# The last batch's transposed xn2 in two PSUM banks, and another order of the tail's VectorE work

## The chip, the cores and the metric

The kernel runs on one core of one Trainium2 chip. The metric is the device time of one execution in microseconds, lower is better. A core has five instruction streams that meet only through semaphores: TensorE (PE, matmuls and transposes), VectorE (DVE), ScalarE (ACT), GpSimd (POOL) and SyncE (SP, which here issues the DMAs).

## The reference

The input x is 8 batches of 512 tokens of 128 features, all fp32. Each batch goes through an attention block and then a gated channel mix; the change is in the second one, for the last batch.

```python
h = layernorm(x) * (1 + ca) + sa
f = h @ W + b;  a = softmax(f f^T + distance_bias);  x = x + ga * (a @ f)
h = layernorm(x) * (1 + cb) + sb
h_prev = h shifted by one token (zeros ahead of the first)
xr = mu_r * h + (1 - mu_r) * h_prev;   xk = mu_k * h + (1 - mu_k) * h_prev
x = x + gb * sigmoid(xr @ W_r) * (square(relu(xk @ W_k)) @ W_v)
```

## The kernel before

The program is written out by hand, engine by engine, in one function; there is no planner. Each engine runs its own list in order and waits on counting semaphores. A loop over steps t = -1..7 (`STEPS`) overlaps the attention of batch t with the channel mix of the batches before it. Batches 0 to 6 are handled whole (128 x 512). Batch 7, which has no other work to overlap with, goes through the mix in two halves of 256 tokens (h = 0, 1), and this tail after the loop is what the change touches.

The eight PSUM banks are E[0..3], O[0..1], A and C; `F0` is the pair (A, C). In the tail the work is this:

- VectorE normalizes half h of batch 7 to xn2 (`normalize`, L504).
- TensorE transposes it into E[h] (`last_h2T`, two transposes of 128 x 128, recorded at L655).
- ScalarE makes u for k and then u for r, the previous token's share, both from E[h] (`previous_token`, L401).
- VectorE then makes xk (L514) and xr (L517) from E[h] and u (`mixed_tokens`). It waits for both u: ScalarE and VectorE never read one bank at the same time.
- TensorE multiplies xk by W_k into O[h] (`last_k`, L807); ScalarE makes relu (L363) and its square (L366); TensorE multiplies by the gated W_v into O[h] (`last_v`).
- TensorE multiplies xr by W_r into E[h] (`last_r`); ScalarE takes tanh (L373).
- VectorE multiplies both into last_gv (`gated_v`, L526), adds x into ys (L642), and SyncE stores 128 KB (L236).

Between these lies the rest of batch 6: its r and v products (`r_of`, `v_of`), its gv on VectorE (L526, 128 x 512), the sum ys on GpSimd (`add_mix`, L308) and the 256 KB store on SyncE (L233). Batch 6's v is in E[3], batch 5's v was in C.

The blocks r, v and the transposes are recorded at one line, that of the helper `each_block` (L655 for transposes, L657 for products). A product in fp32 stands in the trace as two matmuls, a transpose as one. `keep_warm(n)` (L650) issues n products of the identity with itself into bank C, which nobody reads; `WARM` says how many at each of eight places.

TensorE's order in the tail before is: k and r of batch 6, transposes of half 0, v of batch 6, one empty product, transposes of half 1, one empty product, k(0), r(0), one empty product, k(1), v(0), r(1), v(1).

Of the kernel before, what the change touches and what calls it, by code (L numbers as in the profile page):

```python
# [5 lines left out]
ALU = mybir.AluOpType  # L6
ACT = mybir.ActivationFunctionType
# [8 lines left out]
SCALE = 0.01  # L16
GATE_MIN = 0.25
LOWEST = -3.0e38
WARM = (3, 2, 0, 1, 1, 1, 0, 5)


def adaln_attention_channelmix_kernel(
# [22 lines left out]
    H = S // 2  # L45
# [3 lines left out]
    with ExitStack() as ctx:  # L49
        def sb(name, shape, dt=F32):  # L50
            return ctx.enter_context(nc.sbuf_tensor(name, shape, dt))

        def bank(name):
            return ctx.enter_context(nc.psum_tensor(name, [P, 512], F32))

        def sem(name):
            return ctx.enter_context(nc.semaphore(name))


        ident = sb("ident", [P, P])  # L60
# [6 lines left out]
        bias = sb("bias", [P, WIDE])  # L67
# [13 lines left out]
        modT = sb("modT", [P, B, 4])  # L81
# [30 lines left out]
        xn2 = sb("xn2", [P, NT, D])  # L112
        one_less = sb("one_less", [P, 2])
        now = sb("now", [P, 2, B])
        before = sb("before", [P, 2, B])
        u = sb("u", [P, B, 2, S + 1])
        xkT = sb("xkT", [P, S])
        xrT = sb("xrT", [P, S])
# [9 lines left out]
        E = [bank(f"scores{i}") for i in range(NT)]  # L128
# [26 lines left out]
            sem(n) for n in ("pe_shift", "act_exp", "pe_pv", "dve_rl", "dve_x1"))  # L155
        dve_st2, dve_mv2, dve_last_xn2, pool_ve2, pool_rstd2, pool_sh2 = (
            sem(n) for n in ("dve_st2", "dve_mv2", "dve_last_xn2", "pool_ve2", "pool_rstd2", "pool_sh2"))
        act_xn2, pe_h2T, act_u, dve_xk, dve_xr, pool_one_less, pool_mix = (
            sem(n) for n in ("act_xn2", "pe_h2T", "act_u", "dve_xk", "dve_xr", "pool_one_less", "pool_mix"))
        pe_k, act_relu, act_ka, pool_wv, pe_r, act_tanh, pe_v, dve_gv, pool_y, dve_y, stored = (  # L160
            sem(n) for n in ("pe_k", "act_relu", "act_ka", "pool_wv", "pe_r", "act_tanh", "pe_v",
                             "dve_gv", "pool_y", "dve_y", "stored"))

        def blk(j):
            return slice(j * P, (j + 1) * P)

        def blocks(h):
            return range(2 * h, 2 * h + 2)

        def half(h):  # L170
            return slice(h * H, (h + 1) * H)
# [9 lines left out]
        LAST = B - 1  # L181
# [12 lines left out]
        def v_bank(b):  # L194
            return k_bank(b)
# [4 lines left out]
        F0 = (A, C)  # L200
# [137 lines left out]
        def _(act):  # L338
# [58 lines left out]
            def previous_token(b, cols, src, n):  # L397

                act.wait_ge(pe_h2T, n + 1)
                for m in range(2):  # L400
                    act.activation(u[:, b, m, cols.start + 1:cols.stop + 1], src, ACT.Identity,  # L401
                                   scale=before[:, m, b:b + 1], bias=modT[:, b, 2:3]).then_inc(act_u, 1)
# [47 lines left out]
            for h in range(2):  # L450
                if h == 0:
                    tanh(LAST - 1, slice(0, S), r_bank(LAST - 1)[:])
                previous_token(LAST, half(h), E[h][:, 0:H], LAST + h)
            for h in range(2):
                squared_relu(LAST + h, half(h), O[h][:, 0:H])
                tanh(LAST + h, half(h), E[h][:, 0:H])
# [2 lines left out]
        def _(dve):  # L459
# [48 lines left out]
            def mixed_tokens(n, b, cols, src):  # L508

                if n == 0:  # L510
                    dve.wait_ge(pool_mix, 6)
                dve.wait_ge(act_u, 2 * (n + 1))
                at_least(dve, pe_k, min(n, LAST))
                dve.scalar_tensor_tensor(xkT[:, cols], src, now[:, 0, b:b + 1], u[:, b, 0, cols], ALU.mult,  # L514
                                         ALU.add).then_inc(dve_xk, 1)
                at_least(dve, pe_r, min(n, LAST))
                dve.scalar_tensor_tensor(xrT[:, cols], src, now[:, 1, b:b + 1], u[:, b, 1, cols], ALU.mult,  # L517
                                         ALU.add).then_inc(dve_xr, 1)

            def gated_v(n, cols, src):  # L520

                dve.wait_ge(pe_v, n + 1)
                dve.wait_ge(act_tanh, n + 1)
                if n < LAST:
                    at_least(dve, pool_y, n)
                dve.scalar_tensor_tensor((gv if n < LAST else last_gv)[:, cols],  # L526
                                         (th_r if n < LAST else last_th_r)[:, cols], 1.0, src, ALU.add, ALU.mult).then_inc(dve_gv, 1)
# [105 lines left out]

            normalize(xn2, LAST, 0, mv2, rstd2, pool_rstd2, 2 * LAST, dve_last_xn2)
            normalize(xn2, LAST, 1, mv2, rstd2, pool_rstd2, 2 * LAST + 1, dve_last_xn2)
            for h in range(2):
                mixed_tokens(LAST + h, LAST, half(h), E[h][:, 0:H])
            gated_v(LAST - 1, slice(0, S), v_bank(LAST - 1)[:])
            for h in range(2):
                gated_v(LAST + h, half(h), O[h][:, 0:H])  # L640
                dve.wait_ge(dve_gv, LAST + h + 1)
                dve.tensor_tensor(ys[:, LAST, 2 * h:2 * h + 2], xs[:, LAST, 2 * h:2 * h + 2],  # L642
                                  last_gv[:, half(h)].rearrange("p (j d) -> p j d", j=2), ALU.add).then_inc(dve_y, 1)

        @block.tensor
        def _(pe):
            def keep_warm(n):

                for _ in range(n):
                    pe.matmul(C[:, 0:P], ident[:], ident[:], start=True, stop=True)  # L650

            def each_block(js, dst, lhsT, rhs, done, transposed=False):
                for j in js:
                    if transposed:
                        mm = pe.transpose(dst(j), lhsT(j), rhs)  # L655
                    else:
                        mm = pe.matmul(dst(j), lhsT(j), rhs, start=True, stop=True)  # L657
                mm.then_inc(done, 1)


            pe.wait_ge(pool_ident, 2)
            keep_warm(WARM[0])
            pe.wait_ge(c_in, 16)
            pe.transpose(A[:, 0:B], c_sb[:], ident[0:B, 0:B]).then_inc(pe_cT, 1)
            keep_warm(WARM[1])
            wm6 = wm[:].rearrange("p (m d) -> p m d", m=6)
# [12 lines left out]
            each_block(blocks(0), lambda j: E[0][:, blk(j)], lambda j: xn[:, j], ident[:], pe_xnT, True)  # L679
            keep_warm(WARM[6])  # L680
            pe.wait_ge(dve_xn0, 2)
            each_block(blocks(1), lambda j: E[1][:, blk(j % 2)], lambda j: xn[:, j], ident[:], pe_xnT, True)
            pe.wait_ge(wa_in, 32)
            for h in range(2):
# [5 lines left out]
                      start=True, stop=True).then_inc(pe_gate, 1)  # L690
            keep_warm(WARM[2])

# [26 lines left out]
            for t in STEPS:  # L719
# [15 lines left out]
                if 0 <= t:  # L735
# [13 lines left out]
                    if t == 1:  # L749
                        keep_warm(WARM[7])  # L750
                    at_least(pe, dve_x1, NT * t)
# [49 lines left out]
            def last_h2T(h):  # L801
                pe.wait_ge(dve_last_xn2, h + 1)
                each_block(blocks(h), lambda j: E[h][:, blk(j % 2)], lambda j: xn2[:, j], ident[:], pe_h2T, True)

            def last_k(h):
                pe.wait_ge(dve_xk, LAST + h + 1)
# [12 lines left out]
            r_of(LAST - 1)  # L819
            last_h2T(0)  # L820
            v_of(LAST - 1)
            keep_warm(WARM[3])
            last_h2T(1)
            keep_warm(WARM[4])
            last_k(0)
            last_r(0)
            keep_warm(WARM[5])
            last_k(1)
            last_v(0)
            last_r(1)  # L830
# [27 lines left out]
```

## Time and profile before

| what | us |
|---|---|
| median of 3 runs | 123.49 |
| lowest and highest | 122.99, 123.51 |
| the profiled execution's own time | 122.54 |
| its span, first to last instruction | 120.7 |
| TensorE, VectorE, ScalarE, GpSimd busy | 110.4, 89.4, 84.3, 57.1 |
| end of the last VectorE instruction | 118.19 |

Busy times say how full an engine is over the whole span, not what sets the end. For a change in the last 10 us, the rows of that stretch by engine are what counts. Times in the rows count from the start of the span.

### The profile page before, as it was taken

The page shows a single profiled execution, that of the slowest core. Times are in us where ns is not written, and L with a number is a line of the kernel's source. Part 1 is how long each engine was busy: PE and PEld are TensorE (multiplying, and loading weights), DVE is VectorE, ACT ScalarE, POOL GpSimd, SP SyncE. Part 2 cuts the span into 40 slices and gives each one's busy share as a digit, 9 for nine tenths or more (in the row PEclk, how much of TensorE's full clock was granted, in tenths as well). Part 3 has the DMA queues.
Part 4 walks back from the last instruction along what each step waited for, and adds up shares of the span by engine and source line. Part 5 has one row for each costly group of instructions (what it writes and reads, how often), then busy time and mean ns, then how long its engine had stood idle before and what let it go on. Part 6 is the DMA issues. An engine that isn't in the chain of part 4 may idle for free.

```text
span 120.7 us, 2276 instructions
## 1 busy us (share of the span) xinstructions
PE 110.4 (91%) x694; PEld 88.5 (73%) x694; DVE 89.4 (74%) x328; ACT 84.3 (70%) x167; POOL 57.1 (47%) x128
## 2 busy tenths in 40 slices
PE   4989989979999999999999999999999997898980
PEld 4746759866977696859786878778787976696860
DVE  4776964993599839991999299946993499678691
ACT  4356589357977699669956996689776847734860
POOL 5514077714265187608680677248644175045240
PEclk9999999999999999999999999999999999999997
DMA  3770299400000002000300030001100300002006
GB/s 93 194 191 1 41 301 309 98 0 0 0 0 3 0 8 87 0 3 0 92 0 0 0 87 0 0 5 47 40 3 0 87 5 3 0 0 87 0 0 174
DMA packets 9964, 5.91 MB, mean 49 GB/s; under 512 B 849, under 2 KB 9697, under 8 KB 9953
## 3 DMA queue, kind: packets, MB, share of 16 engines
q1 hardware_dynamic: 9936, 5.78, 17.3%
q8 instruction: 5, 0.08, 0.3%
q14 instruction: 7, 0.05, 0.1%
q10 hardware_dynamic: 16, 0.00, 0.0%
HBM read 3.68 MB, written 2.11 MB: 48 GB/s over the span
## 4 chain that ended last, share of the span: by engine, by line
DVE 41%; PE 24%; ACT 19%; issue 10%; DMA 2%; SPq 1%; DVEq 0%; ACTq 0%
DVE scores L580 15%; ACT u L401 9%; ACT pT L358 8%; DVE xs L629 7%; PE pv L793 6%; DVE st L476 5%; PE bank_c L657 4%; DVE xrT L517 4%; PE scores L771 3%; DMA wm<-in_L_wmod_dram 2%; DVE mx L580 2%; DVE mv L482 1%; PE pv L760 1%; DVE nmx L589 1%; DVE nmx L591 1%
## 5 line engine op out<-in xcount | busy, mean ns | idle before, releaser
L343 ACT ACTIVATE xn<-xs,sh,rstd 128x128 f32<-128x128 f32 x56 | 24.0, 506 | 10.7 <-POOL sh L265 10.7
L793 PE MATMUL pv<-ftok,pT 128*128 128x129 f32 x256 | 30.0, 275 | 0.1
L793 PEld LDWEIGHTS pv<-ftok,pT 128*128 128x128 f32 x256 | 29.3, 191 | 0.8 <-issue 0.8
L580 DVE CUSTOM_DVE_ANT_0 scores<-scores,bias 128x512 f32<-128x512 f32 x32 | 21.2, 721 | 0.6 <-PE scores L731 0.6
L358 ACT ACTIVATE pT<-scores 128x512 f32<-128x512 f32 x32 | 16.5, 603 | 6.3 <-PE scores L771 6.3
L263 POOL TENSOR_TENSOR rstd<-ve,neg_half 128x2 f32<-128x2 f32 (+1 forms) x21 | 16.9, 806 | 1.8
L260 POOL TENSOR_SCALAR ve<-mv 128x2 f32<-128x2 f32 (+1 forms) x21 | 4.1, 193 | 26.6 <-DVE mv L482 26.0
L514 DVE SCALAR_TENSOR_TENSOR xkT<-bank_c,now,u 128x512 f32<-128x512 f32 x6 | 4.5, 750 | 16.3 <-ACT u L401 16.3
L476 DVE BATCH_NORM_STATS2 st<-xs 128x6 f32<-128x128 f32 x64 | 14.8, 282 | 1.3 <-DMA xs<-in_L_attn_x_dram 0.6
L725 PE MATMUL scores<-fT_hi 128*128 128x512 f32 x32 | 15.2, 475 | 0.0
L331 POOL TENSOR_TENSOR fT_lo<-fT,fT_hi 128x512 fp32r<-128x512 f32 x7 | 8.9, 1274 | 8.0 <-ACT fT_hi L354 8.0
L731 PE MATMUL scores<-fT_lo,fT_hi 128*128 128x512 f32 x32 | 12.6, 392 | 0.0
L730 PE MATMUL scores<-fT_hi,fT_lo 128*128 128x512 f32 x32 | 12.5, 390 | 0.0
L308 POOL TENSOR_TENSOR ys<-xs,gv 128x512 f32<-128x512 f32 x7 | 8.9, 1278 | 6.6 <-DVE gv L526 6.6
L629 DVE SCALAR_TENSOR_TENSOR xs<-pv,rl,xs 128x128 f32<-128x128 f32 x32 | 9.8, 347 | 0.6
L401 ACT ACTIVATE u<-bank_c,modT,before 128x512 f32<-128x512 f32 x12 | 8.8, 807 | 0.0
L725 PEld LDWEIGHTS scores<-fT_hi 128*128 128x128 f32 x32 | 6.0, 189 | 3.3 <-issue 1.4
L779 PE MATMUL bank_a<-hT,wa 128*128 128x512 f32 x14 | 7.9, 645 | 0.1
L482 DVE BATCH_NORM_AGGREGATE mv<-st 128x2 f32<-128x6 f32 x64 | 8.0, 165 | 0.0
L730 PEld LDWEIGHTS scores<-fT_hi,fT_lo 128*128 128x128 f32 x32 | 6.0, 188 | 2.7 <-POOL fT_lo L331 1.6
L657 PE MATMUL bank_c<-wv_g,kaT 128*128 128x128 f32 x48 | 7.0, 288 | 0.0
L731 PEld LDWEIGHTS scores<-fT_lo,fT_hi 128*128 128x128 f32 x32 | 6.0, 187 | 1.2
(118 smaller groups left out, 199.7 us busy)
## 6 DMA issues: line engine op xcount, KB each, us to landing
xs<-in_L_attn_x_dram SPq DMA_DIRECT2D x7, 256.0 KB, 6.0
out_dram<-ys SPq DMA_DIRECT2D x7, 256.0 KB, 2.3
gates<-gate_dram SPq DMA_DIRECT2D x1, 896.0 KB, 5.5
xs<-in_L_attn_x_dram SPq DMA_DIRECT2D x2, 128.0 KB, 2.2
wm<-in_L_wmod_dram SPq DMA_DIRECT2D x1, 256.0 KB, 3.1
out_dram<-ys SPq DMA_DIRECT2D x2, 128.0 KB, 2.2
wm<-in_L_wmod_dram SPq DMA_DIRECT2D x1, 128.0 KB, 2.9
wa<-in_L_attn_W_dram SPq DMA_DIRECT2D x1, 64.0 KB, 2.7
```

What stands on the lines that cost most here:

```text
L263: pool.tensor_tensor(rs[:, js], ve[:, js], neg_half[:, js], ALU.pow).then_inc(s_rstd, 1)
L343: ins = act.activation(dst[:, j], xs[:, b, j], ACT.Identity, scale=rs[:, j:j + 1], bias=sh[:, j:j + 1])
L358: act.activation(pT[:, i], E[i][:], ACT.Exp).then_inc(act_exp, 1)
L401: act.activation(u[:, b, m, cols.start + 1:cols.stop + 1], src, ACT.Identity, scale=before[:, m, b:b + 1], bias=modT[:, b, 2:3]).then_inc( ...
L476: dve.bn_stats(st[:, j], xs[:, b, j]).then_inc(s_st, 1)
L580: dve.tensor_tensor_reduce(E[i][:], E[i][:], bias[:, (NT - 1 - i) * P:(NT - 1 - i) * P + S], 1.0, LOWEST, ALU.add, ALU.max, mx[:, i:i + 1] ...
L629: dve.scalar_tensor_tensor(xs[:, t, n], ob[:, j, 0:D], rl[:, n:n + 1], xs[:, t, n], ALU.mult, ALU.add).then_inc(dve_x1, 1)
L657: mm = pe.matmul(dst(j), lhsT(j), rhs, start=True, stop=True)
L725: pe.matmul(E[i][:], fT_hi[:, blk(i)], fT_hi[:], start=True, stop=False)
L730: pe.matmul(E[i][:], fT_lo[:, blk(i)], fT_hi[:], start=False, stop=False)
L731: pe.matmul(E[i][:], fT_hi[:, blk(i)], fT_lo[:], start=False, stop=True).then_inc(pe_scores, 1)
L793: mm = pe.matmul(O[h][:, j * (D + 1):(j + 1) * (D + 1)], pT[:, k, blk(2 * h + j)], ftok[:, k], start=(k == 0 and j == 0), stop=(k == NT - ...
```

## The change

ScalarE's u for r of batch 7 now reads a second copy of the transposed half, in bank A for half 0 and bank C for half 1, which TensorE writes with two more transposes per half. VectorE's xk waits only for u for k. VectorE's order becomes xk(0), xr(0), xk(1), gv of batch 6, xr(1), where gv of batch 6 stood behind xr(1). The three empty products in the tail are gone. One semaphore is new.

```diff
-WARM = (3, 2, 0, 1, 1, 1, 0, 5)
+WARM = (3, 2, 0, 0, 0, 0, 0, 5)
  # ScalarE
-                previous_token(LAST, half(h), E[h][:, 0:H], LAST + h)
+                for m, done, bank_of in ((0, pe_h2T, E), (1, pe_h2T_for_r, F0)):
+                    act.wait_ge(done, (LAST + h if m == 0 else h) + 1)
+                    act.activation(u[:, LAST, m, h * H + 1:h * H + H + 1], bank_of[h][:, 0:H], ACT.Identity,
+                                   scale=before[:, m, LAST:], bias=modT[:, LAST, 2:3]).then_inc(act_u, 1)
  # VectorE
-            for h in range(2):
-                mixed_tokens(LAST + h, LAST, half(h), E[h][:, 0:H])
+            def last_mixed_for_k(h):
+                dve.wait_ge(act_u, 2 * (LAST + h) + 1)
+                dve.wait_ge(pe_k, LAST)
+                dve.scalar_tensor_tensor(xkT[:, half(h)], E[h][:, 0:H], now[:, 0, LAST:], u[:, LAST, 0, half(h)],
+                                         ALU.mult, ALU.add).then_inc(dve_xk, 1)
+            def last_mixed_for_r(h):
+                dve.wait_ge(act_u, 2 * (LAST + h) + 2)
+                dve.wait_ge(pe_r, LAST)
+                dve.scalar_tensor_tensor(xrT[:, half(h)], F0[h][:, 0:H], now[:, 1, LAST:], u[:, LAST, 1, half(h)],
+                                         ALU.mult, ALU.add).then_inc(dve_xr, 1)
+            last_mixed_for_k(0)
+            last_mixed_for_r(0)
+            last_mixed_for_k(1)
             gated_v(LAST - 1, slice(0, S), v_bank(LAST - 1)[:])
+            last_mixed_for_r(1)
  # TensorE
             def last_h2T(h):
                 pe.wait_ge(dve_last_xn2, h + 1)
                 each_block(blocks(h), lambda j: E[h][:, blk(j % 2)], lambda j: xn2[:, j], ident[:], pe_h2T, True)
+                if h == 1:
+                    pe.wait_ge(dve_gv, LAST - 1)
+                each_block(blocks(h), lambda j: F0[h][:, blk(j % 2)], lambda j: xn2[:, j], ident[:], pe_h2T_for_r, True)
@@ the tail's order
             last_h2T(0)
             v_of(LAST - 1)
-            keep_warm(WARM[3])
             last_h2T(1)
-            keep_warm(WARM[4])
             last_k(0)
             last_r(0)
-            keep_warm(WARM[5])
             last_k(1)
```

## Rows read from the trace of the kernel before

**Rows 1.** Page, part 2: granted TensorE clock in 40 slices, tenths.
```profile
PEclk9999999999999999999999999999999999999997
```

**Rows 2.** Chain of waits, end of it: start us, us, what.
```profile
116.91 0.42 issue
...
117.77 0.42 DVE ys L642
```

**Rows 3.** Timeline of VectorE, tail: start us, us, instruction, count, idle before.
```profile
111.99 0.60 DVE L504 TENSOR_SCALAR xn<-xs,mv,rstd 128x128 f32<-128x128 f32 x2 [0.61 <-POOL rstd L254]
112.96 0.48 DVE L514 SCALAR_TENSOR_TENSOR xkT<-scores,now,u 128x256 f32<-128x256 f32 x1 [0.37 <-ACT u L401]
...
114.30 0.48 DVE L514 SCALAR_TENSOR_TENSOR xkT<-scores,now,u 128x256 f32<-128x256 f32 x1 [0.46 <-ACT u L401]
114.70 0.47 DVE L517 SCALAR_TENSOR_TENSOR xrT<-scores,now,u 128x256 f32<-128x256 f32 x1
115.09 0.68 DVE L526 SCALAR_TENSOR_TENSOR gv<-th_r,scores 128x512 f32<-128x512 f32 x1
116.02 0.42 DVE L526 SCALAR_TENSOR_TENSOR last_gv<-last_th_r,pv 128x256 f32<-128x256 f32 x1 [0.25 <-PE pv L657]
116.47 0.93 DVE L642 TENSOR_TENSOR ys<-xs,last_gv 128x256 f32<-128x256 f32 x1
```

**Rows 4.** Timeline of GpSimd, tail.
```profile
115.85 1.27 POOL L308 TENSOR_TENSOR ys<-xs,gv 128x512 f32<-128x512 f32 x1 [2.55 <-DVE gv L526]
```

**Rows 5.** Timeline of ScalarE, tail.
```profile
111.91 0.56 ACT L401 ACTIVATE u<-scores,modT,before 128x256 f32<-128x256 f32 x1
...
113.24 1.02 ACT L401 ACTIVATE u<-scores,modT,before 128x256 f32<-128x256 f32 x2 [0.32 <-PE scores L655]
114.24 0.39 ACT L363 ACTIVATE krT<-pv 128x256 f32<-128x256 f32 x1
114.66 0.42 ACT L366 ACTIVATE kaT<-krT 128x256 f32<-128x256 f32 x1
114.98 0.36 ACT L373 ACTIVATE last_th_r<-scores 128x256 f32<-128x256 f32 x1
115.58 0.38 ACT L363 ACTIVATE krT<-pv 128x256 f32<-128x256 f32 x1 [0.23 <-PE pv L807]
```

**Rows 6.** Timeline of TensorE, tail; starts follow the issue, a duration holds its latency.
```profile
111.43 0.44 PE L655 MATMUL scores<-ident,xn 128*128 128x128 f32 x2 [0.38 <-DVE xn L504]
111.71 1.06 PE L657 MATMUL scores<-wv_g,kaT 128*128 128x128 f32 x8
112.60 0.39 PE L650 MATMUL bank_c<-ident 128*128 128x128 f32 x2
112.82 0.38 PE L655 MATMUL scores<-ident,xn 128*128 128x128 f32 x2
...
113.50 0.70 PE L807 MATMUL pv<-xkT,ffn_wT 128*128 128x256 f32 x2
114.04 0.61 PE L657 MATMUL scores<-ffn_wT,xrT 128*128 128x128 f32 x4
...
114.84 0.70 PE L807 MATMUL pv<-xkT,ffn_wT 128*128 128x256 f32 x2
...
116.46 0.71 PE L657 MATMUL pv<-wv_g,kaT 128*128 128x128 f32 x4
```

**Rows 7.** Source view, L236: issue to landing of batch 7's two stores.
```profile
DMA to landing us min/median/max: 2.1/2.2/2.4
```

**Rows 8.** Source view, L233: the same for the seven 256 KB stores.
```profile
DMA to landing us min/median/max: 2.3/2.3/2.4
```

**Rows 9.** Windows: us; PE, PEld, DVE, ACT, POOL busy; PEclk; DMA share; GB/s.
```profile
108.20:110.20 2.00, 2.00 (x14) 1.52 (x14) 1.76 (x10) 0.00 (x1) 0.75 (x2) 1.00 0.45 131
...
119.80:120.00 0.20, 0.00 (x0) 0.00 (x0) 0.00 (x0) 0.00 (x0) 0.00 (x0) 0.50 0.55 154
```

**Rows 10.** Timeline of TensorE, early in the kernel.
```profile
7.10 1.19 PE L686 MATMUL bank_a<-hT,wa 128*128 128x256 f32 x2
```

More of the change, by code:

```diff
@@ L157, in adaln_attention_channelmix_kernel @@
             sem(n) for n in ("dve_st2", "dve_mv2", "dve_last_xn2", "pool_ve2", "pool_rstd2", "pool_sh2"))
+        pe_h2T_for_r = sem("pe_h2T_for_r")
         act_xn2, pe_h2T, act_u, dve_xk, dve_xr, pool_one_less, pool_mix = (
```

## Prediction

> **What bounds the kernel now.** The change lies wholly in the last 9 us, so I read the end of the chain of waits first, then each engine's timeline of that stretch, then the stores. Up to 111.4, where the transposes of half 0 start, nothing is touched.
>
> The chain ends in VectorE's sum for half 1, 117.77 to 118.19, behind 0.42 us that it puts down to no one [rows 2]. VectorE shows what that was: the sum for half 0 took 0.93 where the same sum for half 1 took 0.42, and it began at 116.47, while GpSimd's sum of batch 6 ran from 115.85 to 117.12 [rows 3, 4]. last_gv(0), with one input in PSUM, ran in the same stretch in 0.42 and was not slowed. So GpSimd holds VectorE's sum of two SBUF operands back, and with it last_gv(1) (it starts where that stretch of the chain ends, 116.91 + 0.42, so 117.32), whose v was ready at 117.17 (116.46 + 0.71) [rows 6].
>
> Backwards from there: v(1) started at 116.46, when kaT(1) was ready; relu(1) at 115.58, at the end of k(1) (114.84 + 0.70 = 115.54) [rows 5, 6]; k(1) waited for xk(1), 114.30 + 0.48 = 114.78; and xk(1) waited for both u of half 1, 113.24 + 1.02 = 114.26. That last wait is what the change cuts.
>
> Behind the last sum stand 2.5 us to the end of the span at 120.7. SyncE has just issued 256 KB of batch 6 (at GpSimd's end, 117.12), 128 KB of half 0 (at 117.40 or just after) and 128 KB of half 1 (118.2).
>
> **The change part by part.** I rebuild the tail with durations and spacings from the rows; spacings are from start to start, since each engine overlaps its neighbours.
>
> *TensorE, first half.* One 128-column part takes 0.11 of issue: eight from 111.71 to 112.60 [rows 6]. The transposes into E[0] stay at 111.43, those into A follow, +0.22 (2 x 0.11), so v of batch 6 starts at 111.93 in place of 111.71. Its 0.89 end at 112.82, where the empty product (0.22) stood until 112.82 [rows 6]. The two cancel: the transposes into E[1] start at 112.82 as before (their xn2 is ready at 111.99 + 0.60 = 112.59 [rows 3]) and end at 113.20. Those into C issue to 113.26 and end near 113.42. The new wait for gv of batch 5 costs nothing: the sum and the store that follow that gv are over before the tail begins. GpSimd's gated W_v moves 0.22 later with v of batch 6, which it waits for; it follows at about 113.1 and is first needed after 115.
>
> *k(0) and r(0).* u for k of half 0 ends at 111.91 + 0.56 = 112.47 [rows 5]. xk(0) starts when VectorE is through with xn2, near 112.55 instead of 112.96, and ends at 113.03. TensorE is free only at 113.26, so k(0) moves from 113.50 to 113.26 and no further; it occupies 0.54 (113.50 to 114.04), r(0) 0.44. k(0) is done at 113.26 + 0.70 = 113.96, r(0) at 113.80 + 0.61 = 114.41. TensorE is free at 114.24.
>
> *ScalarE.* u for k of half 1 starts at 113.24 as before and ends at 113.80; u for r starts 0.46 later and ends at 114.26, the two being 1.02 [rows 5]. relu(0) follows at 114.16 to 114.24 (the spacing behind a u of this size, or as before), its square 0.42 later, tanh(0) 0.32 later: 114.90 to 114.98. Nothing is gained up to here: ScalarE is the bound. relu(1) then follows tanh(0) after a spacing of 0.26 to 0.36 (0.36 is its duration), at 115.16 to 115.34, provided k(1) is done.
>
> *k(1).* xk(1) starts at 113.83 instead of 114.30, -0.47, and ends at 114.31. k(1) starts at 114.36 instead of 114.84, and is done at 115.06. So relu(1) is now released by ScalarE's own order, not by k(1). I take 115.18 for it against 115.58: -0.40. Its square adds 0.83 (start to end, the 0.42 and the 0.42 of half 0 less overlap): 116.02.
>
> *VectorE's order and v(0), r(1).* gv of batch 6 starts 0.40 behind xk(1) (114.30 to 114.70), at 114.23, ends at 114.91; xr(1) starts at about 114.83 against 114.70, +0.13, and ends at 115.30. On TensorE v(0) starts when kaT(0) is there, 115.05 to 115.13, and holds it until 115.6; so r(1) wants xr(1) only at 115.6, 0.3 after it is ready. The lateness of xr(1) is thus free; without v(0) ahead it would cost 0.13. r(1) issues until 116.05, v(1) starts when kaT(1) is there, at 116.06 against 116.46: -0.40, and the two meet within 0.05.
>
> *The last two sums.* v(1) ends at 116.77. GpSimd's sum now starts 0.08 behind gv's end (115.77 to 115.85 before), at 114.99, and ends at 116.26 instead of 117.12. last_gv(0) is at 115.8 to 116.2, so the sum for half 0 starts at about 116.26 with GpSimd gone and ends at 116.68. last_gv(1) starts at 116.79 in place of 117.32 and the last sum ends at 117.66 in place of 118.19: **-0.53**, of which 0.40 came from v(1) and 0.13 from GpSimd's hold on VectorE.
>
> *The stores.* A 256 KB store alone lands 2.3 after its issue [rows 8], and its packets take 0.45 of 2.0 = 0.90 of that [rows 9]: 1.4 that don't depend on size. A lone 128 KB store should land in 1.4 + 0.45 = 1.85. The last one took 2.1 [rows 7], its packets running to 119.91 [rows 9], 1.7 after its issue, because it queued behind the 384 KB issued in the 1.1 us before it. After the change these are issued at 116.3, 116.7 and 117.7; with first packets 0.95 after an issue (119.91 less 1.8 of packets less 117.14) the first two drain by 118.6, where the third begins. Bounds for this term: 0 (still 2.1) and -0.30; I take **-0.25**, near the end that the queue's own arithmetic gives.
>
> The DMA page of the Trainium skill ("DMA: Bandwidth & Descriptors", Anatomy of one DMA) gives about 2.0 us fixed plus bytes at 436 GB/s, for stores issued from GpSimd. By it a 128 KB store needs 2.3 and this term would be zero; the trace has 2.1 for one that queued and 2.3 for twice the bytes, so I lean on the rows.
>
> Sum: -0.53 - 0.25 = -0.78. The profiled execution, 122.54 with 1.8 around its span, would become 121.76; it lies 0.95 below the median of the runs, and the difference carries over: 123.49 - 0.78 = **122.7 us**.
>
> What the three empty products were worth is the one edit whose price no row shows. In time of issue they give back 0.66, of which the 0.22 at 112.60 pays for A's transposes; the others stood in waits. Their possible worth is the clock, below.
>
> **The rivals.**
>
> *B, only the chain moves.* The store still takes 2.1, or ScalarE's tanh to relu spacing is its full 0.36 so that relu(1) starts at 115.34, or the sum for half 0 still meets GpSimd. One of them leaves -0.5 (123.0), two leave -0.3 (123.2). For it: TensorE, ScalarE and GpSimd meet within 0.1 us of each other at 116.05 to 116.26. Against: each has been taken at a spacing that the rows show.
>
> *C, the wait that is cut is not what held xk(1).* If VectorE is still held to about 114.3 by the second u, or reading E[1] beside ScalarE's read of C slows both, the tail stays: 123.5. Against it: xr(0) ran beside u for k of half 1 in 0.47, as xr(1) did without it [rows 3].
>
> *D, the slower clock.* The products gone, the tail runs on transposes and short bursts with waits between. The granted clock stayed full to slice 39 and fell only in the last one, after TensorE's last matmul [rows 1]. Early in the kernel a pair of 256-column parts took 1.19 [rows 10] where k's pair takes 0.70 [rows 6], a ratio of 1.7. If that rate came back from k(1) on, k(1) would cost +0.49 and v(1) another +0.5: +0.99 - 0.78 = +0.2, 123.7; from the first transposes on, v of batch 6 adds 0.6 and the transposes 0.3 to that, 124.6. It decides from the point where the rate falls before k(1), at 114.36; a fall behind k(1) only eats the gain. Against it: before the change TensorE already stood idle from 111.05 to 111.43 with the clock kept, and the idle stretches that I find after the change (114.24 to 114.36, 114.9 to 115.1) are shorter than that.
>
> A rule of the Trainium skill speaks for D: by "TensorE: Matmul & The Clock Gate", Part 4, a transpose does not engage the full clock as a product does. By it three products are not replaced by the four transposes, and D would stand higher. No row before separates the two, since transposes here always stand among products.
>
> *E, TensorE's order.* If gv of batch 6 on VectorE takes longer or waits, xr(1) slides past 115.6, and r(1), which stands ahead of v(1) in TensorE's list, pushes v(1) one for one. It needs 0.3 of slip. At 0.3 beyond that the time is 123.0 to 123.1.
>
> **How the numbers follow.** Forecast 0.50 (its own range 122.4 to 122.95), B 0.20, E 0.06, C 0.11, D 0.13. 0.5% (0.62 us, about what a measurement of this kernel tells from no change) lies at 122.87, inside the forecast's own range. Four fifths of the forecast's chance (0.40) and, with the runs' own spread of 0.5 us, some 0.06 of B, C and E fall below it: faster 0.46. The other side begins at 124.11, inside D's 123.7 to 124.6: some two thirds of D (0.09) and 0.01 of the rest, slower 0.10. Within 0.5%: 0.44. The range goes from 122.2 (the forecast, with 0.2 to 0.3 more from the waits) to 123.6, which takes in B, C and E and leaves D out.
>
> **What the profile after would show.** u for k of half 1 still at 113.2, xk(1) 0.45 to 0.5 earlier, relu(1) released by ScalarE and not by k(1), at 115.2; v(1) at 116.1; the sum for half 0 at 0.42 and not 0.93, behind GpSimd's end; last store landing in 1.8 to 1.9, and the span 119.9 to 120.0. Wrong if TensorE's parts show spacings of 0.2 in the tail (D), if xk(1) is still at 114.3 (C), or if v(1) starts at the end of r(1) later than 116.2 (E).

## The result, and the profile after

The changed kernel takes 122.08 us (median of 4 runs, 121.79 to 122.34) against 123.40 (4 runs, 122.99 to 123.51): ratio 0.9898, 95% interval 0.9865 to 0.9932. The forecast was 122.7 with a range of 122.2 to 123.6: the way was right, the time lies 0.1 below the range, and the gain is 1.3 us where 0.78 was forecast. Ratios and intervals leave out an execution that stands more than 1.5% above the fastest of the same kernel; among the kernels below this happens only with the 27 empty products at the start.

The profiled execution took 121.97 with a span of 120.2. VectorE's timeline of its tail (the stretch from the first transposes of half 0 on), to hold against [rows 3]:

```profile
112.25 0.60 DVE L509 TENSOR_SCALAR xn<-xs,mv,rstd 128x128 f32<-128x128 f32 x2 [0.60 <-POOL rstd L255]
112.78 0.48 DVE L644 SCALAR_TENSOR_TENSOR xkT<-scores,now,u 128x256 f32<-128x256 f32 x1
...
114.10 0.48 DVE L644 SCALAR_TENSOR_TENSOR xkT<-scores,now,u 128x256 f32<-128x256 f32 x1 [0.39 <-ACT u L457]
114.51 0.68 DVE L531 SCALAR_TENSOR_TENSOR gv<-th_r,scores 128x512 f32<-128x512 f32 x1
115.10 0.48 DVE L650 SCALAR_TENSOR_TENSOR xrT<-bank_c,now,u 128x256 f32<-128x256 f32 x1
...
116.50 0.42 DVE L661 TENSOR_TENSOR ys<-xs,last_gv 128x256 f32<-128x256 f32 x1
...
117.50 0.42 DVE L661 TENSOR_TENSOR ys<-xs,last_gv 128x256 f32<-128x256 f32 x1
```

GpSimd's timeline, to hold against [rows 4]:

```profile
115.26 1.28 POOL L309 TENSOR_TENSOR ys<-xs,gv 128x512 f32<-128x512 f32 x1 [1.47 <-DVE gv L531]
```

ScalarE's, against [rows 5]:

```profile
113.51 0.56 ACT L457 ACTIVATE u<-scores,modT,before 128x256 f32<-128x256 f32 x1 [0.31 <-PE scores L674]
113.97 0.56 ACT L457 ACTIVATE u<-bank_c,modT,before 128x256 f32<-128x256 f32 x1
114.42 0.38 ACT L364 ACTIVATE krT<-pv 128x256 f32<-128x256 f32 x1
114.83 0.42 ACT L367 ACTIVATE kaT<-krT 128x256 f32<-128x256 f32 x1
115.16 0.37 ACT L374 ACTIVATE last_th_r<-scores 128x256 f32<-128x256 f32 x1
115.42 0.38 ACT L364 ACTIVATE krT<-pv 128x256 f32<-128x256 f32 x1
```

TensorE's, against [rows 6]:

```profile
111.70 0.44 PE L674 MATMUL scores<-ident,xn 128*128 128x128 f32 x2 [0.39 <-DVE xn L509]
111.97 0.38 PE L674 MATMUL bank_a<-ident,xn 128*128 128x128 f32 x2
112.19 1.06 PE L676 MATMUL scores<-wv_g,kaT 128*128 128x128 f32 x8
113.09 0.38 PE L674 MATMUL scores<-ident,xn 128*128 128x128 f32 x2
...
114.64 0.70 PE L829 MATMUL pv<-xkT,ffn_wT 128*128 128x256 f32 x2
115.30 0.71 PE L676 MATMUL pv<-wv_g,kaT 128*128 128x128 f32 x4
115.85 0.61 PE L676 MATMUL scores<-ffn_wT,xrT 128*128 128x128 f32 x4
116.30 0.71 PE L676 MATMUL pv<-wv_g,kaT 128*128 128x128 f32 x4
```

TensorE's first row shows the catch: the tail begins at 111.70, 0.27 later than before, though nothing ahead of it was changed. Measured from these first transposes of half 0, xk(1) comes at +2.40 (before +2.87), k(1) at +2.94 (+3.41), v(1) at +4.60 (+5.03), and the last sum ends at +6.22 (+6.76). The sum for half 0 takes 0.42 where it took 0.93. The source view of the two last stores, against [rows 7], has 1.8 for the last one:

```profile
DMA to landing us min/median/max: 1.8/2.1/2.4
```

From the first transposes to the end of the span the two kernels differ by 9.27 - 8.50 = 0.77, and by own time less the start of those transposes by 11.11 - 10.27 = 0.84. The forecast for this stretch was 0.78. The rest of the 1.3 had to be found.

### The profile page after: what moved, and what is told of

Read it like the earlier page. It is cut to its first block, busy times and chain, and to the rows that moved or that the text cites. A ratio compares the mean times of both kernels' runs of the same rounds, so it can differ in the third digit from the quotient of the medians.

```text
span 120.2 us, 2274 instructions
## 1 busy us (share of the span) xinstructions
PE 110.2 (92%) x692; PEld 88.4 (74%) x692; DVE 89.0 (74%) x328; ACT 84.2 (70%) x167; POOL 57.0 (47%) x128
## 4 chain that ended last, share of the span: by engine, by line
DVE 43%; PE 25%; ACT 16%; issue 10%; DMA 2%; POOL 2%; DVEq 0%; ACTq 0%; POOLq 0%
DVE scores L585 15%; ACT pT L359 7%; ACT u L402 7%; DVE xs L634 7%; PE pv L812 6%; DVE st L481 6%; PE bank_c L676 5%; DVE xrT L522 4%; PE scores L790 3%; DVE mx L585 2%; DVE mv L487 2%; DMA xs<-in_L_attn_x_dram 2%; DVE nmx L594 1%; POOL rstd L255 1%; PE pv L779 1%
```

## The experiments

Three figures are given for each trace: **tail**, from the first transposes of half 0 to the end of the last VectorE sum, and **behind**, from there to the end of the span. **Head** is the start of VectorE's first ftok (a part of the attention of batch 0 that follows the scores), in us from the start of the span.

| kernel | own time of the profiled execution | head | tail | behind | own time less start of first transposes |
|---|---|---|---|---|---|
| before | 122.54 | 14.77 | 6.76 | 2.51 | 11.11 |
| before again | 123.15 | 15.39 | 6.75 | 2.61 | 11.11 |
| after | 121.97 | 15.09 | 6.22 | 2.28 | 10.27 |
| after again | 122.08 | 15.06 | 6.23 | 2.30 | 10.31 |
| after, third | 122.34 | 15.62 | 6.22 | 2.21 | 10.27 |
| after, fourth | 122.20 | 15.30 | 6.23 | 2.25 | 10.28 |
| before, no products | 123.49 | 16.09 | 6.63 | 2.56 | 10.98 |
| before, gv moved | 122.29 | 14.97 | 6.65 | 2.30 | 10.74 |
| both of these, one bank | 122.03 | 14.75 | 6.54 | 2.21 | 10.58 |
| after, products back | 122.75 | 15.66 | 6.52 | 2.29 | 10.56 |
| after, gv last | 122.96 | 15.74 | 6.37 | 2.57 | 10.70 |
| before, no store of batch 6 | 123.20 | 15.84 | 6.76 | 2.29 | 10.85 |
| after, v split | 122.06 | 15.37 | 6.10 | 2.29 | 10.15 |
| after, two products in the head | 121.66 | 14.83 | 6.23 | 2.28 | 10.27 |
| before, two products in the head | 122.81 | 15.14 | 6.76 | 2.55 | 11.12 |
| before, 27 products at the start | 129.23 | 21.32 | 6.76 | 2.50 | 11.19 |
| after, 27 products at the start | 126.60 | 19.63 | 6.22 | 2.25 | 10.27 |
| after, v split, two products in the head | 121.84 | 15.13 | 6.10 | 2.30 | 10.14 |

The last column is the one that repeats: 11.11 twice for before, 10.27 to 10.31 in four traces of after. Between the head and the first transposes lie 96.4 to 96.7 in all of them. So what the own times of one kernel differ by stands in the head.

Does the change reach the head? Leaving out the kernels with added products, the six traces of before and its variants have heads of 14.75 to 16.09 (mean 15.30), the seven of after and its variants 15.06 to 15.74 (mean 15.41). Nothing in them makes the head of the changed kernel the quicker one.

### The kernel before against itself

> The kernel before itself, timed against itself, no edit. The profile of before had its last VectorE sum at 118.2 and a span of 120.7, own time 122.54, while its timed runs gave 123.0 to 123.5; the change gave -1.3 on medians where the two traces differ by 0.8 from the tail's first transposes to the end. Theory H (head): executions of one kernel differ by how early TensorE's parts speed up in the first 12 us, and the profiled one of before was a lucky one; then this run's profile has a span of 121 to 121.8 with all of the excess before 15 us, tail from the first transposes of half 0 to the end 9.3 as before, ratio 1.000 within 0.002. Theory T (tail): the timed runs lose something in the tail that the first profile did not; then the tail part of this profile is over 9.6.

No edit. 122.97 (12 runs) against 123.12 (24 runs), ratio 0.9979, interval 0.9958 to 0.9999. The span of its profile is 121.4, 0.7 longer than that of before; 0.62 of that stand in the head (15.39 against 14.77), the tail is the same. So theory H holds for the traces: the profiled execution that the forecast was built on had a quick head. The timed executions have no trace, but each has its mean granted clock, and it goes with their time: of these 36 executions of before, the ten at 0.996 or less took 122.4 to 122.9, and 18 of the 19 at 0.998 or more took 123.1 to 123.6. In the traces a lower mean is the granted clock's fall to 0.50 behind TensorE's last product, which stands at about 119.4 of the span in before (head 14.77) and nowhere in the trace with the slowest head (16.09, below). That the scatter of the timed executions is the head's is thus well supported, but no trace shows it for each.

### The changed kernel again

> The changed kernel again, no edit, five rounds against before on one chip. If the true gain is the tail's 0.8 us, ratio 0.9935 (0.992 to 0.995). If the gain is 1.3 us as first measured, 0.990; then half a microsecond of it lies outside what the two tails show, and theory H asks that the spans of after vary less or start faster than those of before.

No edit. 121.84 (6 runs) against 123.12, ratio 0.9892, interval 0.9866 to 0.9919. By its median the gain is 1.28 again; by its trace it is 0.8.

### Only the products taken out

```diff
-WARM = (3, 2, 0, 1, 1, 1, 0, 5)
+WARM = (3, 2, 0, 0, 0, 0, 0, 5)
```

> Before, with only the three empty products of the tail taken out (WARM entries 3 to 5 to 0). Own theory (products hid in waits): h2T(1) moves 0.22 earlier, so u for k of half 1 at 113.0, xk(1) at 114.1, k(1) at 114.6, v(1) at 116.3: -0.2 in the tail, 0.998. Clock theory: spacings of TensorE's parts rise to 0.2 somewhere in the tail and the time rises by 0.2 or more. Rival: the products are what costs 0.5 us in the timed runs and the ratio is 0.994.

122.78 (12 runs) against 123.12, ratio 0.9964, interval 0.9944 to 0.9984. The interval takes in both the 0.998 expected and the 0.9944 of the rival that gives the products 0.5 us; the trace decides. The tail is 0.13 shorter, somewhat less than the 0.2 expected, and k(1) comes at +3.28. The transposes of half 1 start only 0.18 earlier (113.72 less 112.51, against 1.39 in before), 0.06 behind the end of their xn2, and their pair takes 0.44 where it took 0.38:

```profile
113.72 0.44 PE L655 MATMUL scores<-ident,xn 128*128 128x128 f32 x2
```

TensorE's spacings in this tail stay at 0.11, so the products are not what keeps its rate up. The rule of the Trainium skill on transposes ("TensorE: Matmul & The Clock Gate", Part 4) is not touched by this run, which adds no transposes. The changed kernel, with four more transposes and three products fewer, bears on it: there the spacing is 0.11 as well and the granted clock reads 1.00 until 120.0, so what the prediction made of the rule did not come about. This trace also has the slowest head of all (16.09), in TensorE's timeline:

```profile
10.10 0.80 PE L725 MATMUL scores<-fT_hi 128*128 128x512 f32 x1
10.69 0.63 PE L730 MATMUL scores<-fT_hi,fT_lo 128*128 128x512 f32 x1
11.12 0.63 PE L731 MATMUL scores<-fT_lo,fT_hi 128*128 128x512 f32 x1
11.54 0.63 PE L725 MATMUL scores<-fT_hi 128*128 128x512 f32 x1
11.97 0.63 PE L730 MATMUL scores<-fT_hi,fT_lo 128*128 128x512 f32 x1
12.40 0.63 PE L731 MATMUL scores<-fT_lo,fT_hi 128*128 128x512 f32 x1
12.82 0.45 PE L725 MATMUL scores<-fT_hi 128*128 128x512 f32 x1
```

And the same place in before:

```profile
10.06 0.52 PE L725 MATMUL scores<-fT_hi 128*128 128x512 f32 x1
10.41 0.40 PE L730 MATMUL scores<-fT_hi,fT_lo 128*128 128x512 f32 x1
10.65 0.40 PE L731 MATMUL scores<-fT_lo,fT_hi 128*128 128x512 f32 x1
10.88 0.39 PE L725 MATMUL scores<-fT_hi 128*128 128x512 f32 x1
```

The reader is to look at the starts: the same products follow each other at 0.43 until 12.8 in the one and at 0.23 from 10.4 on in the other. Seven of these products take 3.01 in the one (10.10 to 13.11) and 1.73 in the other (10.06 to 11.79): that 1.28 is the 1.3 us between these two heads.

### Only gv of batch 6 moved

```diff
-            for h in range(2):
-                mixed_tokens(LAST + h, LAST, half(h), E[h][:, 0:H])
+            def last_mixed(h, m):
+                ...   # half h, m = 0 for k and 1 for r: bank E[h], behind both u, as before
+            last_mixed(0, 0)
+            last_mixed(0, 1)
+            last_mixed(1, 0)
             gated_v(LAST - 1, slice(0, S), v_bank(LAST - 1)[:])
+            last_mixed(1, 1)
```

> Before, with only VectorE's order changed: gv of batch 6 between the last xk and the last xr, the same banks and waits, products kept. Own theory: GpSimd's sum starts 0.4 earlier (115.45 to 116.7), so it meets the sum for half 0 (116.47) for only 0.25, that sum takes 0.65, last_gv(1) starts at 117.2, -0.1; xr(1) is 0.4 to 0.5 later at 115.2, and r(1) wants it only at 115.8; the last store queues less, -0.1. Together -0.2, 0.998. Rival: xr(1) late pushes r(1) and v(1), slower by 0.1 to 0.2, 1.001.

122.56 (7 runs) against 123.12, ratio 0.9946, interval 0.9919 to 0.9972. Tail 6.65, behind it 2.30 instead of 2.5 to 2.6. The sum for half 0 takes 0.53, since GpSimd's is nearly through when it starts (VectorE and GpSimd, timelines):

```profile
116.59 0.53 DVE L650 TENSOR_TENSOR ys<-xs,last_gv 128x256 f32<-128x256 f32 x1
```

```profile
115.58 1.27 POOL L308 TENSOR_TENSOR ys<-xs,gv 128x512 f32<-128x512 f32 x1 [2.16 <-DVE gv L526]
```

A move of one instruction, at no cost elsewhere, is worth 0.37 by the last column of the table, where 0.2 was expected. 0.11 of it is the tail, as forecast; the rest is the last store, for which 0.1 was expected: it lands in 1.8 instead of 2.1. The rival, that a later xr(1) pushes r(1) and v(1), did not come about: v(1) starts at +5.03 in both.

### The changed kernel with the products back

This run and the next three are one execution each; only their traces are used.

```diff
-WARM = (3, 2, 0, 0, 0, 0, 0, 5)
+WARM = (3, 2, 0, 1, 1, 1, 0, 5)
 ...
-            def keep_warm(n):
+            def keep_warm(n, into=C):
 ...
             v_of(LAST - 1)
+            pe.wait_ge(act_tanh, LAST)
+            keep_warm(WARM[3], r_bank(LAST - 1))
             last_h2T(1)
+            keep_warm(WARM[4], r_bank(LAST - 1))
             last_k(0)
             last_r(0)
+            keep_warm(WARM[5], r_bank(LAST - 1))
             last_k(1)
```

> The changed kernel with the three empty products put back (into the bank of batch 6's r, since C is read by ScalarE there). All figures are the stretch from the first transposes of half 0 to the end of the last VectorE sum, before 6.76, after 6.22. Own theory (TensorE and ScalarE bound): the product ahead of the transposes of half 1 pushes them by 0.22 and everything behind, 6.44; the other two stand in waits. Rival (products hidden anyway): 6.22. Clock theory: with products TensorE's parts would be no quicker, because the spacing in the tail of after is already 0.11.

Tail 6.52: 0.30 longer, not 0.22. The products don't all stand in waits here. k(0) waits for nothing any more and takes its turn behind the second product; the third stands straight ahead of k(1), whose xk is ready (TensorE and VectorE, timelines):

```profile
115.34 0.39 PE L669 MATMUL scores<-ident 128*128 128x128 f32 x2
115.56 0.60 PE L829 MATMUL pv<-xkT,ffn_wT 128*128 128x256 f32 x2
```

```profile
114.82 0.48 DVE L644 SCALAR_TENSOR_TENSOR xkT<-scores,now,u 128x256 f32<-128x256 f32 x1 [0.61 <-ACT u L457]
```

xk(1) is there at 115.30, 0.23 later than in after from the first transposes (the product ahead of the transposes of half 1), and k(1) starts at 115.56, 0.26 behind it instead of 0.06. ScalarE's slack takes up most of the second delay: relu(1), now released by k(1), comes 0.28 later and v(1) 0.29. An empty product that hid in a wait costs once that wait is taken away.

### The changed kernel with gv behind xr(1)

```diff
             last_mixed_for_k(1)
-            gated_v(LAST - 1, slice(0, S), v_bank(LAST - 1)[:])
             last_mixed_for_r(1)
+            gated_v(LAST - 1, slice(0, S), v_bank(LAST - 1)[:])
```

> The changed kernel with gv of batch 6 behind xr(1) again. Own theory: gv ends 0.4 later, GpSimd's sum ends near 117.2 (on after's clock), so the sum for half 0 (116.5) is held back again to about 0.9 and the last sum ends 0.2 to 0.3 later: 6.45 to 6.55, and the last store queues again, 2.5 instead of 2.3 behind it. Rival (the order matters only for the store): 6.22 and 2.5.

Tail 6.37, behind 2.57. The store's part came as expected (+0.29), the tail's at 0.15, below the 0.2 to 0.3 expected. v(1) starts at +4.60 as in after: xr(1) starting 0.54 earlier (+2.86 instead of +3.40) gives nothing back, since r(1) starts at +4.15 in both. What costs the 0.15 is GpSimd's hold on the sum for half 0 (VectorE and GpSimd):

```profile
117.07 0.77 DVE L661 TENSOR_TENSOR ys<-xs,last_gv 128x256 f32<-128x256 f32 x1
117.76 0.41 DVE L531 SCALAR_TENSOR_TENSOR last_gv<-last_th_r,pv 128x256 f32<-128x256 f32 x1
```

```profile
116.28 1.27 POOL L309 TENSOR_TENSOR ys<-xs,gv 128x512 f32<-128x512 f32 x1 [1.93 <-DVE gv L531]
```

### Products out and gv moved, but one bank

```diff
-WARM = (3, 2, 0, 1, 1, 1, 0, 5)
+WARM = (3, 2, 0, 0, 0, 0, 0, 5)
  # and VectorE's order as in "only gv of batch 6 moved"
```

> Before with gv of batch 6 moved and without the products, but one bank and both u waited for: the change less its two banks. Products out alone gave 6.63, gv moved alone 6.65 and 2.30 behind it. Own theory: they add, 6.52, so the second bank is worth 0.3. Rival: the bank is worth nothing because ScalarE is the bound (relu(0) cannot start before the second u either way): then 6.3 or less.

Tail 6.54, behind 2.21. The two add, within 0.02 of the 6.52 that their tails make together. Against after the second bank is worth 0.32 of tail, 0.31 by the last column of the table, though it adds four transposes.

### The store of batch 6 left out

This kernel leaves batch 6 of the output unwritten.

```diff
-            for b in range(LAST):
+            for b in range(LAST - 1):
                 sp.wait_ge(pool_y, b + 1)
 ...
+            sp.wait_ge(pool_y, LAST)
-            sp.wait_ge(stored, 16 * (B + 1))
+            sp.wait_ge(stored, 16 * B)
```

> Before with the 256 KB store of batch 6 left out (that batch of the output is not written; its sum is still made). Own theory: the last store no longer queues, lands in 1.8 instead of 2.1, and 2.25 to 2.3 stand behind the last sum instead of 2.5; the tail stays 6.76 with the sum for half 0 at 0.93, because GpSimd's sum is what holds it, not the store. Rival (fixed cost): still 2.1 and 2.5.

Tail 6.76, behind 2.29; both 128 KB stores land in 1.8 (source view of their line):

```profile
DMA to landing us min/median/max: 1.8/1.8/1.8
```

The sum for half 0 still takes 0.93, ending 0.28 behind GpSimd's. So the queue was the store's 0.3, and GpSimd's sum, not its store, the hold. The Trainium skill ("DMA: Bandwidth & Descriptors", Anatomy of one DMA), whose figures are for DMAs issued from GpSimd, would give an estimate of 2.3 for 128 KB. These stores are issued by SyncE, and 1.8 was measured: the figures do not carry over to them.

### More executions of the changed kernel

> The changed kernel a third time. All traces so far agree on the tail (from the first transposes of half 0 to the end of the span 9.3 before, 8.5 after) and on the middle (96.4 to 96.7 from VectorE's first ftok to those transposes), and differ by up to 1.3 in the head, by when TensorE's 512-column scores products go from 0.43 to 0.23 apart. Theory S (sampling): the head is drawn alike for both kernels and the medians of few executions scatter; then more executions bring the difference of medians from 1.3 towards 0.8 to 1.0, ratio 0.992 to 0.9935, and the lowest times of the two kernels stand 0.8 apart. Theory K (the change reaches the head): the difference stays 1.3, ratio 0.989.

122.40 (12 runs) against 122.72 (23 runs): ratio 0.9962, interval 0.9936 to 0.9988, where the same pair had given 0.9892 when the changed kernel was first timed again, and the two intervals don't meet. So an interval from executions that were measured together is narrower than the scatter from one such session to the next. The tail of the trace is 6.22 as ever.

> The changed kernel once more. Over all executions so far it stands 0.8 below before (22 against 63, medians 122.22 and 122.99). Theory S: 0.992 to 0.9955 here. Theory K: 0.989.

121.74 (12 runs) against 122.92 (17 runs): ratio 0.9923, interval 0.9899 to 0.9947. Over all executions, before has a median of 122.99 (80, of 122.35 to 123.61) and after 122.18 (34, of 121.44 to 122.80). The medians differ by 0.81 and the means by 0.87, with 0.71 to 1.02 as 95% by resampling the executions as if they were independent. They are not quite: the four sessions, the last three each on another chip, gave gains by median of 1.32, 1.27, 0.32 and 1.18. By the times alone theory S is the likelier one and no more. What decides against theory K (1.3) are the traces: the stretch from the first transposes on differs by 0.80 to 0.84, the stretch between head and transposes does not differ, and the heads of the changed kernel are no quicker. How much a session's chip has to do with the draw was not tested.

### Two more empty products in the head

```diff
-WARM = (3, 2, 0, 0, 0, 0, 0, 5)
+WARM = (3, 3, 0, 0, 0, 0, 1, 5)
  # before: from (3, 2, 0, 1, 1, 1, 0, 5) to (3, 3, 0, 1, 1, 1, 1, 5)
```

> The changed kernel with two more empty products in the head (WARM entry 1 from 2 to 3, entry 6 from 0 to 1), in waits of TensorE at 4.3 and 6.1. If the late step of TensorE's rate in the head follows what TensorE did before it, the step comes before the first scores product more often: first ftok at 14.4 to 15.0 in the profile instead of 14.8 to 16.1, times 0.3 to 0.6 below after, and less scatter. Rival: the step does not depend on it and the products only delay the transposes of xn by 0.1 to 0.2: the same or slower by 0.1.

> Before with the same two products in the head. With the head steadier in both, the difference of this one to the changed kernel with them is the tail's worth alone: 0.8 (theory S), or 1.3 if the tail part of the change is worth more than its traces show.

The changed kernel with them: 121.64 (6 runs, 121.54 to 122.00), ratio 0.9912, interval 0.9889 to 0.9935, 0.8 below the changed kernel measured beside it. Before with them: 122.53 (12 runs, 121.57 to 123.16), ratio 0.9972, interval 0.9943 to 1.0001, with three executions at 121.6 and a scatter no smaller than without. The heads in the traces, 14.83 and 15.14, lie within those of kernels without the products. Six executions that lie close together are not proof against a draw that has moved whole sessions. The three at 121.57 to 121.61 are harder to put down to luck: the lowest of 80 executions of before is 122.35. None of them has a trace, so what they gained is open.

### A long run of products at the start

```diff
-WARM = (3, 2, ...
+WARM = (27, 2, ...
```

> Before with 24 more empty products at the very start of TensorE's list (27 instead of 3), so that TensorE's rate has stepped up before the first products that anyone waits for. Slower than before by about 4 to 6 us, which is wanted. If the scatter of before (1.2 us from lowest to highest) is that step, the scatter here is under 0.5 us. Both theories expect the tail at 6.76 and 2.5 behind it.

> The changed kernel with the same 24 products at the start. Theory S (sampling of the head): its median lies 0.8 us (0.7 to 0.95) below that of d1_before_warm, tail 6.22 and 2.3 behind it. Theory K (the change is worth 1.3 and part of it is outside the tail): 1.2 to 1.4 below.

128.97 (6 runs, 127.49 to 131.23) and 128.32 (6 runs, 126.60 to 128.93). The scatter grew instead of falling, under 0.5 having been expected, so the experiment missed its aim; 0.65 between the medians leans to theory S and is no proof. Mean granted clock and traces say why. The two executions of before with the products that have a mean of 0.994 took 127.5 and 127.6, the four at 0.974 to 0.981 took 128.9 to 131.2. In the traced one of these four the granted clock fell back (busy time by window: us, PE, PEld, DVE, ACT, POOL, PEclk, DMA share, GB/s; then TensorE's timeline):

```profile
12.00:13.00 1.00, 0.43 (x2) 0.19 (x2) 0.53 (x4) 0.47 (x1) 0.52 (x1) 1.00 0.00 0
13.00:14.00 1.00, 0.79 (x3) 0.79 (x4) 1.00 (x4) 0.16 (x2) 0.00 (x0) 0.56 0.00 0
14.00:15.00 1.00, 1.00 (x3) 0.48 (x3) 0.75 (x7) 0.65 (x2) 0.09 (x1) 0.50 0.00 0
```

```profile
11.99 0.44 PE L655 MATMUL scores<-ident,xn 128*128 128x128 f32 x2 [0.48 <-DVE xn L504]
13.21 0.69 PE L655 MATMUL scores<-ident,xn 128*128 128x128 f32 x2 [0.78 <-DVE xn L504]
13.69 1.06 PE L686 MATMUL bank_a<-hT,wa 128*128 128x256 f32 x2
```

In the traced execution of the changed kernel with the same products it did not, and the same products stand at the quick rate:

```profile
12.31 0.44 PE L674 MATMUL scores<-ident,xn 128*128 128x128 f32 x2 [0.78 <-DVE xn L509]
12.59 0.60 PE L705 MATMUL bank_a<-hT,wa 128*128 128x256 f32 x2
```

Tails and behind are once more 6.76 and 2.50, 6.22 and 2.25.

### Batch 6's v split around the transposes of half 1

```diff
-            def v_of(b):
+            def v_of(b, js=range(NT)):   # the blocks js of v; the last block signals
 ...
-            v_of(LAST - 1)
+            v_of(LAST - 1, range(NT - 1))
             last_h2T(1)
+            v_of(LAST - 1, range(NT - 1, NT))
```

> The changed kernel with batch 6's v split: three of its four blocks ahead of the transposes of half 1, the fourth behind them. Those transposes then start 0.22 earlier (their xn2 has been ready 0.24 before), and with them both u, relu(0), k(1), r(1) and v(1): from the first transposes to the last sum 6.0 instead of 6.22, 2.3 behind it, time 0.2 below after. Rival: TensorE's own order (r(1) ahead of v(1)) or k(0) holds it: 6.1 to 6.22.

121.88 (6 runs), ratio 0.9924, interval 0.9896 to 0.9951. Tail 6.10: half of the forecast gain. The number is the one of the rival, but its mechanism is not what the rows show. The transposes of half 1 start at +1.21 instead of +1.39, 0.06 behind the end of their xn2, so VectorE holds them there; and their pair takes 0.44 instead of 0.38, as when the products were taken out of before (VectorE, TensorE and ScalarE, timelines):

```profile
112.46 0.60 DVE L509 TENSOR_SCALAR xn<-xs,mv,rstd 128x128 f32<-128x128 f32 x2 [0.61 <-POOL rstd L255]
113.12 0.44 PE L674 MATMUL scores<-ident,xn 128*128 128x128 f32 x2
113.60 0.56 ACT L457 ACTIVATE u<-scores,modT,before 128x256 f32<-128x256 f32 x1 [0.19 <-PE scores L674]
```

u for k starts at +1.69 instead of +1.81, and that 0.12 goes through unchanged to relu(1) (+3.60 for +3.72), r(1) (+4.03 for +4.15), v(1) (+4.48 for +4.60) and the last sum. r(1) and kaT(1) still end their hold on v(1) within 0.06 of each other, as in after, so TensorE's order is near to binding, but it does not set the 6.10.

> The changed kernel with batch 6's v split and the two more products in the head: the split is worth 0.12 by its trace (6.10 against 6.22), the head products 0.3 to 0.7 by the medians of one call, so 121.3 to 121.7, ratio 0.987 to 0.990, faster than both kernels. If the head products only had good draws, 121.9, ratio 0.992.

121.68 (6 runs, 121.33 to 122.18), ratio 0.9898, interval 0.9866 to 0.9929, against 121.74 for the changed kernel measured beside it. That lies within the 121.3 to 121.7 expected, and no kernel here was lower but for the 121.64 of the changed kernel with the two products alone. By medians the two cannot be told apart; by the trace (tail 6.10) it is 0.12 ahead of it.

## Why the prediction missed, step by step

**The tail was right, within 0.03 at every step.** With the first transposes taken as the start in both, every step of the sum can be held against its row: v of batch 6 forecast at 111.93, measured 111.92 after taking off the 0.27; xk(1) 113.83 and 113.83; k(1) 114.36 and 114.37; relu(1) 115.18 and 115.15, released by ScalarE and not by k(1); v(1) 116.06 and 116.03; last sum's end 117.66 and 117.65. -0.53 was forecast and -0.54 found. Even the profiled execution of after is near its forecast: 121.97 against 121.76; its later start adds 0.27, and the tail and the store take 0.06 more off than forecast.

**GpSimd's hold was right.** The sum for half 0 takes 0.42 now, starting 0.04 before GpSimd's ends. Where GpSimd's sum reaches further into it, it takes 0.53, 0.77 and 0.93, and ends about 0.28 behind GpSimd's each time.

**The store was right in kind and slightly low in size.** -0.25 taken, the last one lands in 1.8 instead of 2.1, -0.3, the far bound of the term. Leaving out the store of batch 6 shows that it was the queue.

**The products were right as the sum used them.** They paid for the transposes into A. Taken out of before they are worth 0.13, since the transposes of half 1 then wait for their xn2; put back into after they cost 0.30. That "the others stood in waits" held only for before.

**What failed is the last step of the sum**, "it lies 0.95 below the median of the runs, and the difference carries over". The 0.95 was taken as a property of profiling. About half of it was that one execution, whose head was quick (14.77, beside 15.39 in the next trace of the same kernel): it stands 0.45 below 122.99, the median of 80 executions. The other half was luck on the other side: the first three runs of before, at 123.49, had drawn slow. The profiled execution of after stands 0.11 below its median, so nothing of the kind carried over. The forecast gain of 0.78 taken from that gives 122.21, and 34 executions of after have 122.18. Of the 0.6 between the forecast and 122.08, 0.5 is the base that it started from (123.49 against 122.99) and 0.1 the draw of four executions of after. That the gain came out at 1.3 was luck of the same kind: 0.4 from before (123.40 against 122.99) and 0.1 from after.

**The range failed with it.** Its lower end stood 0.5 below the forecast and was argued from waits alone. The runs' spread of 0.5 went into the chances and not into the range, though it moves the base and the result alike, and the profiled execution stood 1.0 from the highest of them. The rows at hand held a hint: [rows 10] shows a pair at 1.19 that takes 0.70 later; I used it to price a rival in the tail and did not ask when that rate ends and whether it ends at the same time in each execution.

**The rivals.** B (only the chain moves), C (the wait cut was not the one) and E (r(1) ahead of v(1)) did not come about, though E was near: r(1) issues until 116.30 and v(1) starts there. D, the clock in the tail, did not either: with the products out TensorE's spacing stays at 0.11 in every trace. The slow rate that it feared is at work, but at the other end of the kernel.

## What to carry to other kernels

Before a gain of under 1% is added to a median, cut the trace at the place where the change begins: the part from there on repeated within 0.05 us for each kernel (two traces of before, four of after), the times of the whole only within 1.3 to 1.4. A ratio from four runs against four can be off by more than its interval says when executions that are measured together draw alike; a kernel timed against itself shows how wide the scatter is. In a tail, count what the second engine and the store queue are doing at the same moment: moving one VectorE instruction ahead of another set GpSimd's sum and the 256 KB store free earlier and was worth 0.37, where the second bank was worth 0.31.

## What the runs showed of the hardware that was not expected

- TensorE's rate early in the kernel steps from 0.43 to 0.23 between 512-column products at a moment that moves between executions of one kernel, in these traces anywhere from 10.1 to 12.9 us where no products were added at the start. The granted clock of the profile reads 1.00 for all of that stretch; the spacing of the products is what shows it. That this is the lower of the clock's two levels is an inference: a pair of 256-column products takes 1.19 there [rows 10], and 1.06 and 1.22 in the trace where the granted clock is recorded at 0.50 to 0.56, but 0.60 to 0.70 where it is 1.00 and the spacing is quick.
- The rate can be lost again between two bursts: with 27 products at the start the granted clock fell to 0.50 at 13 us in one kernel and stayed at 1.00 in the other, both with TensorE idle for 0.78 of the 1.22 us between the two pairs of transposes. What decides between the two was not tested.
- VectorE's sum of two SBUF operands (128x256, 0.42 alone) took 0.93, 0.77 and 0.53 beside GpSimd's sum, always ending 0.27 to 0.29 behind it. The SBUF page of the Trainium skill ("SBUF — State Buffer", SBUF: two separate sides) says of such a pair that the later one blocks fully for the other's whole instruction. As an estimate, an end 0.42 behind GpSimd's would follow; 0.28 was measured. VectorE's product of one PSUM and one SBUF operand took 0.42 beside it, as alone.
- A 128 KB store that nothing is queued ahead of lands in 1.8 (both, with the store of batch 6 left out), a 256 KB one in 2.3 [rows 8], and the 128 KB one behind 384 KB issued in the 1.1 us before it in 2.1 [rows 7].
